# First attention of a two-layer Flamingo block: 1/sum of the softmax applied per head in the additions to x, another order of TensorE's unit, other PSUM banks

### What does this kernel compute?

```python
def _L0_xattn_ref(latents, context, Wq, Wk, Wv, Wo):
    hidden_states = jnp.concatenate([context, latents], axis=1)
    q = (latents @ Wq).reshape(b, q_len, 4, 8, 128)
    k = (hidden_states @ Wk).reshape(b, kv_len, 4, 128)
    v = (hidden_states @ Wv).reshape(b, kv_len, 4, 128)
    scores = jnp.einsum('bqhgd,bkhd->bhgqk', q, k) / math.sqrt(128)
    attn = jax.nn.softmax(scores, axis=-1)
    out = jnp.einsum('bhgqk,bkhd->bqhgd', attn, v)
    return out.reshape(b, q_len, 4096) @ Wo
...
x = x + jnp.tanh(g_xattn[0]) * _L0_xattn_ref(_layernorm(x), ctx_4096, ...)
x = x + jnp.tanh(g_ffn[0]) * _L0_ffn_ref(_layernorm(x), ...)
x = x + jnp.tanh(g_xattn[1]) * _L1_xattn_ref(_layernorm(x), ctx_4096, mask, ...)
x = x + jnp.tanh(g_ffn[1]) * _L1_ffn_ref(_layernorm(x), ...)
```

### What does the change do?

The probabilities are no longer multiplied by 1/sum. They are transposed as the exponential leaves them, from a buffer that is now double (by parity of the unit). GpSimd only doubles the context columns. `gain` holds tanh(gate)/sum for each of the four blocks, and the product with Wo is no longer summed over the two heads in PSUM: each head and half has its own group of three matmuls and its own addition to x, scaled by its gain. The third transpose chunk goes to the bank of the first, and the second half of the Wo product has the third transpose bank alone. TensorE's unit begins with the product with V; the transposes of the next unit are spread over the end of this one; the queries are projected four units ahead. The K and V projections use other banks and are split over two places of the unit.

```diff
-QLEAD = 3
+QLEAD = 4
...
-        prob = sb(r0, "prob", [P, 4, KVL0])
-        probn = sb(r0, "probn", [P, 4, NCH0 * P])
+        prob = sb(r0, "prob", [P, 2, 4, NCH0 * P])
         pT_hi = sb(r0, "pT_hi", [P, NCH0, 2 * SEQ], F32R)
         pT_lo = sb(r0, "pT_lo", [P, 2, 2 * SEQ], F32R)
         oT_hi = sb(r0, "oT_hi", [P, 2 * SEQ], F32R)
         oT_lo = sb(r0, "oT_lo", [P, 2 * SEQ], F32R)
         nmax = sb(r0, "nmax", [P, 4])
-        rsum = sb(r0, "rsum", [P, 4])
+        rsum = sb(r0, "rsum", [P, 2, 4])
         rinv = sb(r0, "rinv", [P, 4])
+        gain = sb(r0, "gain", [P, 4])
...
+        pT_bank, wo_bank = [bank_t[0], bank_t[1], bank_t[0]], [bank_b, bank_t[2]]
...
-        Q_PARTS = ((0,), (1,), (2, 3))
+        Q_PARTS = ((0, 1), (2, 3))
...
+        def pT_chunk(i, j, c):
+
+            return prob[:, i % 2, j, c * P:(c + 1) * P]
+
         def pe_pT(pe, g, i, chunks):
+
             for c in chunks:
                 if c == 0:
-                    pe.wait_ge(a_norm, per_g(4 * UNITS0, g) + 4 * i + 4)
+                    pe.wait_ge(a_exp, per_g(4 * UNITS0, g) + 4 * i + 4 + 2)
+                    if i:
+                        pe.wait_ge(a_tlo, per_g(3 * UNITS0, g) + 3 * i)
                 if c == 2:
                     pe.wait_ge(a_dup, per_g(UNITS0, g) + i + 1)
-                    pe.wait_ge(a_acc, per_g(2 * UNITS0, g) + 2 * i + 2)
+                    pe.wait_ge(a_tlo, per_g(3 * UNITS0, g) + 3 * i + 1)
                 for j in range(4):
-                    mm = pe.transpose(bank_t[c][:, j * P:(j + 1) * P], probn[:, j, c * P:(c + 1) * P], ident[:, :])
+                    mm = pe.transpose(pT_bank[c][:, j * P:(j + 1) * P], pT_chunk(i, j, c), ident[:, :])
                 mm.then_inc(a_t, 1)
 
...
-        def pe_wo(pe, g, i, c, last):
+        def pe_wo(pe, g, i, hh):
             par = (i // 4) % 2
-            if c == 0:
+            if hh == 0:
                 if i % 4 == 0:
                     pe.wait_ge(a_wo_lo, per_g(PAIRS0, g) + i // 4 + 1)
                 pe.wait_ge(a_olo, per_g(UNITS0, g) + i + 2)
-                pe.wait_ge(a_acc, per_g(2 * UNITS0, g) + 2 * i + 2)
-                if i in (11, 12, 13) and not last:
-                    pe.wait_ge(a_vTc, per_g(3, g) + 3 + i - 10)
-            dst = bank_b if c == 0 else bank_t[2]
-            for hh in range(2):
+            for c in range(TB):
+                pe.wait_ge(a_acc, per_g(4 * UNITS0, g) + 4 * i + 2 * hh + c + 1)
                 q0 = hh * SEQ + c * P
                 for n, (o, w) in enumerate(((oT_hi, wo_hi), (oT_hi, wo_lo), (oT_lo, wo_hi))):
-                    mm = pe.matmul(dst[:, :], o[:, q0:q0 + P], w[:, par, hh, :], start=hh == 0 and n == 0,
-                                   stop=hh == 1 and n == 2)
-            mm.then_inc(a_wo, 1)
+                    mm = pe.matmul(wo_bank[c][:, :], o[:, q0:q0 + P], w[:, par, hh, :], start=n == 0, stop=n == 2)
+                mm.then_inc(a_wo, 1)
 
...
-        k_bank = (bank_b, bank_o, bank_a)
-        v_bank = (bank_b, bank_a, bank_o)
+        kv_bank = (bank_a, bank_s[1], bank_o)
...
         def pe_unit0(pe, g, i, last):
 
             ahead = not (last and i + 2 >= UNITS0)
             blk = not (last and i + QLEAD >= UNITS0)
-            pe_pT(pe, g, i, (0, 1))
+            nxt = not (last and i + 1 >= UNITS0)
+            if i == 14 and not last:
+                pe.wait_ge(a_klo, per_g(3, g) + 4)
+            if i in (11, 12, 13) and not last:
+                pe.wait_ge(a_vTc, per_g(3, g) + 3 + i - 10)
+            pe_pv(pe, g, i)
             if blk:
                 if i == 14 and not last:
-                    pe.wait_ge(a_klo, per_g(3, g) + 4)
-                if i == 0:
-                    pe.wait_ge(a_vlo, per_g(3, g) + 3)
+                    pe.wait_ge(a_klo, per_g(3, g) + 5)
                 pe_q(pe, g, i + QLEAD, 0)
-            pe_pT(pe, g, i, (2,))
+            if ahead:
+                pe_scores(pe, g, i + 2, 0)
+                pe_scores(pe, g, i + 2, 1)
             if blk:
                 pe_q(pe, g, i + QLEAD, 1)
-            if i == 14 and not last:
-                pe.wait_ge(a_klo, per_g(3, g) + 6)
-            pe_pv(pe, g, i)
+            if ahead:
+                pe_scores(pe, g, i + 2, 2)
+                pe_scores(pe, g, i + 2, 3)
+            pe_wo(pe, g, i, 0)
+            if not last:
+                if i in (10, 11, 12):
+                    if i == 10:
+                        pe.wait_ge(a_wkv_lo, g + 2)
+                    pe_vT(pe, bank_o, i - 10)
+                if i in (13, 15):
+                    if i == 13:
+                        pe_k(pe, 2)
+                    else:
+                        pe_v(pe, 2)
+                    pe.wait_ge(a_qlo, per_g(UNITS0, g) + i + QLEAD + 1)
+                    if i == 13:
+                        pe_k(pe, 0)
+                    else:
+                        pe_v(pe, 0)
+            if nxt:
+                pe_pT(pe, g, i + 1, (0, 1))
             if last and i >= 14:
 
                 if i == 14:
...
                 else:
                     pe.wait_ge(l_lo, NT + 2)
                 pe_ln(pe, 1, i - 14, ln1_banks)
-            if blk:
-                pe_q(pe, g, i + QLEAD, 2)
-            if ahead:
-                pe_scores(pe, g, i + 2, 0)
-                pe_scores(pe, g, i + 2, 1)
-            pe_wo(pe, g, i, 0, last)
-            if ahead:
-                pe_scores(pe, g, i + 2, 2)
-                pe_scores(pe, g, i + 2, 3)
-            pe_wo(pe, g, i, 1, last)
-            if not last:
-                if i in (10, 11, 12):
-                    if i == 10:
-                        pe.wait_ge(a_wkv_lo, g + 2)
-                    pe.wait_ge(a_acc, per_g(2 * UNITS0, g) + 2 * i + 3)
-                    pe_vT(pe, bank_b, i - 10)
+            pe_wo(pe, g, i, 1)
+            if not last and i in (13, 15):
+                pe.wait_ge(a_exp, per_g(4 * UNITS0, g) + 4 * (i + 2) + 4 + 2)
                 if i == 13:
-                    pe.wait_ge(a_qlo, per_g(UNITS0, g) + i + QLEAD + 1)
-                    pe_k(pe, 2)
-                    pe.wait_ge(a_acc, per_g(2 * UNITS0, g) + 2 * i + 3)
-                    pe_k(pe, 0)
                     pe_k(pe, 1)
-                if i == 15:
-                    pe_v(pe, 2)
-                    pe.wait_ge(a_acc, per_g(2 * UNITS0, g) + 2 * i + 3)
-                    pe_v(pe, 0)
-                    pe.wait_ge(a_qlo, per_g(UNITS0, g) + i + QLEAD + 1)
+                else:
                     pe_v(pe, 1)
+            if nxt:
+                pe_pT(pe, g, i + 1, (2,))
 
...
         def ac_exp(ac, g, i, j):
             ac.wait_ge(a_max, per_g(4 * UNITS0, g) + 4 * i + j + 1)
-            ac.wait_ge(a_norm, per_g(4 * UNITS0, g) + 4 * i)
-            ac.wait_ge(a_dup, per_g(UNITS0, g) + i)
-            ac.activation(prob[:, j, :], bank_s[j % 2][:, 0:KVL0], ACT.Exp, bias=nmax[:, j:j + 1],
-                          accum_out=rsum[:, j:j + 1]).then_inc(a_exp, 1)
+            if j == 0 and i >= 2:
+                ac.wait_ge(a_t, per_g(3 * UNITS0, g) + 3 * (i - 1))
+                ac.wait_ge(a_gain, per_g(UNITS0, g) + i - 1)
+            ac.activation(prob[:, i % 2, j, 0:KVL0], bank_s[j % 2][:, 0:KVL0], ACT.Exp, bias=nmax[:, j:j + 1],
+                          accum_out=rsum[:, i % 2, j:j + 1]).then_inc(a_exp, 1)
 
...
+        def ac_pT(ac, g, i, c):
+            ac.wait_ge(a_t, per_g(3 * UNITS0, g) + 3 * i + c + 1)
+            ac.activation(pT_hi[:, c, :], pT_bank[c][:, :], ACT.Copy).then_inc(a_thi, 1)
+
         def ac_unit0(ac, g, i, last):
             ahead = not (last and i + 2 >= UNITS0)
             blk = not (last and i + QLEAD >= UNITS0)
+            nxt = not (last and i + 1 >= UNITS0)
             p = i // 4
-            for c in range(NCH0):
-                ac.wait_ge(a_t, per_g(3 * UNITS0, g) + 3 * i + c + 1)
-                ac.activation(pT_hi[:, c, :], bank_t[c][:, :], ACT.Copy).then_inc(a_thi, 1)
-
-                if c == 2 and i % 4 == 1 and not (last and p + 1 >= PAIRS0):
-                    ac_wo(ac, g, p + 1)
-                if c == 2 and i % 4 == 2 and not (last and p + 2 >= PAIRS0):
-                    ac_wq(ac, g, p + 2)
-                if c == 2 and i == 4 and not last:
+            ac.wait_ge(a_pv, per_g(UNITS0, g) + i + 1)
+            ac.activation(oT_hi[:, :], bank_o[:, :], ACT.Copy).then_inc(a_ohi, 1)
+            if i % 4 == 1 and not (last and p + 1 >= PAIRS0):
+                ac_wo(ac, g, p + 1)
+            if i % 4 == 2 and not (last and p + 2 >= PAIRS0):
+                ac_wq(ac, g, p + 2)
+            if last and i == 13:
+                ac.wait_ge(a_q, KV0 * UNITS0)
+                ac_gu(ac, 0, 0, 0, 0, 0)
+            if ahead:
+                ac_exp(ac, g, i + 2, 0)
+                ac_exp(ac, g, i + 2, 1)
+            if blk:
+                ac_q(ac, g, i + QLEAD)
+            if ahead:
+                ac_exp(ac, g, i + 2, 2)
+                ac_exp(ac, g, i + 2, 3)
+            if not last:
```

(197 more changed lines are left out.)

4 lines of the change are left out of this document (2 added, 2 removed).

### What did one profiled run look like?

One profiled execution on the slowest core, in us unless ns is written; L12 is line 12 of the kernel. 1 busy time (PEld: TensorE's weight loads), 2 busy tenths in 40 slices (PEclk: granted clock), 3 DMA queues, 4 the chain that ended last, 5 costly groups with the idle time before them and its releaser, 6 DMA issues.

```text
span 1725.1 us, 25445 instructions
## 1 busy us (share of the span) xinstructions
PE 1598.7 (93%) x8824; PEld 1366.5 (79%) x8824; DVE 1206.2 (70%) x1942; ACT 794.5 (46%) x1574; POOL 479.8 (28%) x312
## 2 busy tenths in 40 slices
PE   6889998999988998999799998899999999989999
PEld 5778777778777887778688787888888888877887
DVE  5788768787778867888841525788888888885232
ACT  3444444444444444444443333555545545544443
POOL 3121112121112111221244444445444544520000
PEclk8999999999999999999999999999999999999999
DMA  5000100001000000000023333011111201002222
GB/s 179 13 25 13 37 25 17 23 19 31 25 27 14 24 13 25 25 19 13 7 82 102 91 105 98 25 49 49 36 36 49 61 24 36 21 4 56 73 67 86
DMA packets 102480, 74.44 MB, mean 43 GB/s; under 512 B 33904, under 2 KB 89200, under 8 KB 102384
## 3 DMA queue, kind: packets, MB, share of 16 engines
q1 hardware_dynamic: 102384, 73.23, 14.4%
HBM read 71.12 MB, written 2.10 MB: 42 GB/s over the span
## 4 chain that ended last, share of the span: by engine, by line
PE 60%; DVE 18%; issue 13%; POOL 5%; ACT 3%; DVEq 0%; DMA 0%; SPq 0%; POOLq 0%; ACTq 0%
PE bank_a L438 12%; PE bank_s L438 6%; PE bank_b L522 6%; PE bank_s L478 5%; PE bank_t L522 5%; PE bank_o L438 5%; PE bank_t L489 5%; DVE probn L785 5%; PE bank_t L975 4%; PE bank_o L506 3%; PE bank_b L438 3%; DVE vw_lo L1516 2%; POOL q_rms L1620 2%; PE bank_b L975 1%; PE bank_t L1224 1%
## 5 line engine op out<-in xcount | busy, mean ns | idle before, releaser
L900 POOL TENSOR_TENSOR probn<-prob,rinv 128x512 f32<-128x512 f32 x64 | 68.4, 1068 | 673.4 <-DVE rinv L780 673.4
L663 ACT ACTIVATE prob<-bank_s,nmax 128x320 f32<-128x320 f32 x256 | 133.1, 525 | 188.5 <-DVE nmax L775 188.5
L785 DVE TENSOR_SCALAR probn<-prob,rinv 128x256 f32<-128x256 f32 x256 | 196.3, 826 | 2.3
L438 PE MATMUL bank_a<-xT_hi,wq_hi 128*128 128x512 f32 (+1 forms) x512 | 185.1, 361 | 1.9 <-DVE qT_lo L790 1.1
L438 PE MATMUL bank_a<-xT_hi,wq_lo 128*128 128x512 f32 (+1 forms) x512 | 173.8, 340 | 0.0
L438 PE MATMUL bank_a<-xT_lo,wq_hi 128*128 128x512 f32 (+1 forms) x512 | 173.1, 338 | 0.0
L715 ACT ACTIVATE pT_hi<-bank_t 128x512 fp32r<-128x512 f32 x192 | 107.7, 598 | 60.6 <-PE bank_t L489 60.4
L775 DVE TENSOR_REDUCE nmax<-bank_s 128x1 f32<-128x320 f32 x256 | 115.2, 484 | 5.2 <-PE bank_s L478 3.1
L813 DVE TENSOR_TENSOR pT_lo<-bank_t,pT_hi 128x512 fp32r<-128x512 f32 x128 | 82.4, 686 | 44.7 <-ACT pT_hi L715 44.7
L522 PE MATMUL bank_b<-wo_hi,oT_hi 128*128 128x512 f32 x128 | 56.2, 439 | 57.3 <-DVE oT_lo L830 51.9
L489 PE MATMUL bank_t<-ident,probn 128*128 128x128 f32 x768 | 105.9, 274 | 2.5 <-issue 2.3
(11 more groups left out here) (238 smaller groups left out, 4780.1 us busy)
## 6 DMA issues: line engine op xcount, KB each, us to landing
stage<-in_wq SPq DMA_DIRECT2D x16, 512.0 KB, 3.7
stage<-in_wo SPq DMA_DIRECT2D x16, 512.0 KB, 3.4
stage<-in_wq1T SPq DMA_DIRECT2D x16, 512.0 KB, 3.7
stage<-in_wo1T SPq DMA_DIRECT2D x16, 512.0 KB, 3.6
stage<-in_wg0T SPq DMA_DIRECT2D x22, 256.0 KB, 3.0
stage<-in_wu0T SPq DMA_DIRECT2D x22, 256.0 KB, 3.4
stage<-in_wd0T SPq DMA_DIRECT2D x22, 256.0 KB, 3.4
stage<-in_wg1T SPq DMA_DIRECT2D x28, 128.0 KB, 2.3
```

The lines of the kernel that those rows point to most:

```text
L438: mm = pe.matmul(out_ap, a(c), b(c), start=first and c == chunks[0] and n == 0, stop=last and c == chunks[-1] and n == len(passes) - 1)
L663: ac.activation(prob[:, j, :], bank_s[j % 2][:, 0:KVL0], ACT.Exp, bias=nmax[:, j:j + 1], accum_out=rsum[:, j:j + 1]).then_inc(a_exp, 1)
L785: ve.tensor_scalar(probn[:, j, 0:SEQ], prob[:, j, 0:SEQ], rinv[:, j:j + 1], None, ALU.mult).then_inc(a_norm, 1)
```

### How fast was the old version?

| what | value |
|---|---|
| time, median of 3 runs | 1725.06 us (1717.65 to 1730.06) |
| span of the profiled execution | 1725.1 us |
| TensorE busy, whole span | 1598.7 us (93%) |
| VectorE busy, whole span | 1206.2 us (70%) |
| ScalarE busy, whole span | 794.5 us (46%) |
| GpSimd busy, whole span | 479.8 us (28%) |
| 300 to 400 us: TensorE, VectorE, ScalarE, GpSimd busy | 89.86, 81.57, 46.21, 20.32 us |
| 300 to 400 us: granted TensorE clock, share of full speed | 0.95 |
| 400 to 500 us: TensorE busy, granted clock | 93.17 us, 0.98 |

### Did it help?

New time over old: 0.9713, so faster.

The kernel after takes 1676.14 us, median of 4 runs (1674.07 to 1677.57), against 1726.13 us for the kernel before beside it: a ratio of 0.9713, 95% interval 0.9685 to 0.9741. It is 50 us faster; 1679 us was forecast.

The account below looks back on a forecast made before the run. The prediction took TensorE to bound the first attention, with only its waits and clock able to give anything. 1725 us less 51 of waits and 18 from the clock, plus 23 of new waits, gave 1679 us, range 1652 to 1708.

Parts of the forecast that it names:

- The 51 us of waits for oT_lo: First attention: TensorE's output product waits for oT_lo 29 times, 50.7 us in all; these waits should go, 51 us less.
- 18 us from the clock: First attention: TensorE's granted clock, 0.95 as a mean from 300 to 400 us, should rise, saving an estimated 18 us.
- 69 us saved: First attention: the forecast's saving, made of 51 us of waits for oT_lo and 18 us from the clock.
- More matmuls ahead of the output product: TensorE's list: 12 query and 12 score matmuls before the output product, where 6 and 6 stood, give oT_lo more cover.
- 0.3 us of new wait in each unit, 19 us: Product with V, directly behind the third transpose: six matmuls (1.4 us) of cover leave 0.3 us wait in 64 units, 19 us.
- an addition queued in front of the third transpose's subtraction: VectorE's list: an addition of 0.75 us just before the third transpose's 0.69 us subtraction, part of the 0.3 us wait's reason.
- 4 us at the new K and V places: K and V projections at their new places in the unit: an estimated 4 us of new wait.
- 69 and 23: Forecast's two sides: 69 us saved (51 waits, 18 clock) against 23 us of new waits (19 third transpose, 4 K and V).

### Why was the prediction right?

**The cause.** Before the change, GpSimd's split of the next weight fell on VectorE's four normalising multiplications. One of them was held up as a whole, 0.34 us becoming up to 2.49 us; oT_lo, the low part of the product with V, stands behind them in VectorE's list and came late, and TensorE stood still and then ran at 1.2 GHz for a while. With only ScalarE's copy moved so that the split falls elsewhere, and every multiplication kept, the kernel before went from 1726.1 to 1645.7 us. ScalarE's copy itself was not the delay: where it stood ahead of the copy of the product with V, from 435.94 to 436.99 us, ScalarE then idled for 1.00 us until that product was ready. The change took the multiplications away and so ended the same collision: with the per-head scaling alone, in the old order, the kernel took 1653.5 us. The whole change took 1676.1 us, since its new order gives part back.

**The 51 us of waits for oT_lo.** The forecast said that they would go. Right: 51.9 us in 30 cases over the execution became 5.2 us in 2.

**18 us from the clock, and so 69 us saved.** The mechanism was right, the sum too small. With the split moved and all else kept, the kernel took 80.4 us less, not 69. The waits for oT_lo are 50.7 of these (51.9 us less the 1.2 left), and three more waits at the same matmul, for which the profile names no releaser ("issue"), are 5.4. That leaves 24 us for the clock and for what a restart costs beside it. The clock's part is an estimate: as a mean over the first attention it was 0.97, and 0.03 of 830 us is 25 us, against 1.00 with the split moved; both are rounded to a hundredth, so it lies between 17 and 29 us, and 18 is not shown to be wrong. The rows, of the kernel before, of the one with the split moved, and of the kernel after (the first number is the length of the stretch; then busy us of TensorE's matmuls, its weight loads, VectorE, ScalarE and GpSimd; the clock is third from the end):

```profile
40.00:870.00 830.00, 754.88 (x3864) 634.09 (x3863) 644.46 (x1063) 381.23 (x902) 152.43 (x101) 0.97 0.07 21
```

```profile
40.00:790.00 750.00, 731.30 (x3873) 619.42 (x3872) 578.11 (x1063) 380.49 (x903) 152.12 (x101) 1.00 0.08 24
```

```profile
40.00:816.00 776.00, 748.32 (x3866) 615.67 (x3865) 541.27 (x997) 372.93 (x900) 122.13 (x101) 0.99 0.07 23
```

**More matmuls ahead of the output product.** The forecast counted this as a help. It was not needed: with the scaling in the old order, and so with the old cover, TensorE waited 0.5 us for oT_lo. Nor does it help by itself. With the new order alone, the multiplications and the summed output product kept, the kernel took 1802.7 us: the wait only moved on, from the output product to the scores, which waited 76.9 us for the exponential. A longer cover for one result does not help when the next result in VectorE's list stands behind the same obstacle.

**0.3 us of new wait in each unit, 19 us.** The forecast had this wait behind the third transpose, which now stands directly before the product with V, and its size was about right. Putting it there in the otherwise old order, with the scaling, took the kernel from 1653.5 to 1670.5 us, 17 us. An undisturbed unit of the kernel after takes 10.80 us, where it took 10.44 or 10.57. The reason given for the wait was partly wrong. The forecast had an addition queued in front of the third transpose's subtraction. In the timeline of the kernel after, the columns being start, duration, engine, line and, in brackets, the idle time before:

```profile
390.90 0.60 PE L498 MATMUL bank_t<-ident,prob 128*128 128x128 f32 x4
391.16 0.74 DVE L833 SCALAR_TENSOR_TENSOR x_sb<-bank_b,gain,x_sb 128x512 f32<-128x512 f32 x1
...
391.26 0.48 PE L515 MATMUL bank_o<-pT_hi,v_hi 128*128 128x512 f32 x1
...
391.54 0.60 ACT L725 ACTIVATE pT_hi<-bank_t 128x512 fp32r<-128x512 f32 x1 [1.13 <-PE bank_t L498]
...
392.18 0.69 DVE L842 TENSOR_TENSOR pT_hi<-bank_t,pT_hi 64x512 fp32r<-64x512 f32 x1 [0.27 <-ACT pT_hi L725]
...
392.51 0.40 PE L515 MATMUL bank_o<-pT_hi,v_lo 128*128 128x512 f32 x1
...
392.93 0.50 PE L515 MATMUL bank_o<-pT_hi,v_hi 128*128 128x512 f32 x1
393.26 0.39 PE L515 MATMUL bank_o<-pT_hi,v_lo 128*128 128x512 f32 x1
```

The addition begins at 391.16 us and is over at 391.90, before the copy on ScalarE ends at 392.14. The subtraction waits for the copy alone, 0.27 us, and ends at 392.87; the seventh matmul begins at 392.93 us, where the rhythm of 0.23 us gave 392.74, and the next one 0.33 us behind it: 0.3 us in all. So the chain is the transpose, the copy of 0.60 us and the subtraction of 0.69 us, a little longer than the six matmuls that cover it. The weight load of this product shows it in 60 cases from 40 to 790 us, columns total us, times, longest:

```profile
PEld bank_o L515 <- DVE pT_hi L842: 34.5, 60, 3.4
```

In the old order, three query matmuls stood between.

**4 us at the new K and V places.** Not borne out as a cost of the places. The last six units of the second group, five of which hold its K and V work, take 80.5 us with the split moved and 84.9 us in the kernel after, but 85.0 us already with the scaling alone, where this work stands in its old places.

**What the forecast had no term for.** The scaling itself costs something: with it alone the kernel took 1653.5 us, 8 us more than with the split moved, and the K and V units just named show part of it. No run shows why. The other 6 us (1676.1 less 1670.5) belong to the rest of the new order. The traces put most of them at the end of the attention: from the start of its last product with V to the end of the span it is 867.1 us with the third transpose moved in the old order, and 872.6 us in the kernel after. There TensorE waits 2.6 us for oT_lo, which stands behind the statistics of the next layer norm in VectorE's list, and then runs at a granted clock of 0.50 from 807.1 to 809.5 us.

So 80 us were to be won and some 30 were given back (8, 17 and 6), where the forecast had 69 and 23. Both sides were too small and the errors partly cancel; that 1676 us lay within 3 us of 1679 is luck, that the collision's waits and the lower clock behind them went is not.

**The collision.** The Trainium skill, page "SBUF — State Buffer", section "Who interferes with whom", states that GpSimd and VectorE share one pair of ports as an exclusive lock for a whole instruction, that `tensor_scalar` can take the pair in its fast mode, and that an instruction of VectorE with at most one input in SBUF outside such a mode does not. The traces agree: the multiplication, from SBUF to SBUF, goes from 342 ns to as much as 2494, while the subtraction that makes oT_lo, with one input in PSUM and one in SBUF, stays at 0.69 us under a split of 2.40 us.

### What carries over to other kernels?

When one engine's instructions of the same shape have a median of 0.34 us and a maximum of 2.5 us, look in the timeline for what ran beside the long ones before rewriting anything; moving the other engine's work to a gap may be worth more than removing the victim, as it was here by 8 us against the scaling alone and by 30 us against the whole change. When a wait is to be hidden behind more work, follow the late engine's list one result further, to see who waits next. And a product should not follow its last operand's transpose directly: count the copy (0.60 us here) and the subtraction (0.69 us) between against the matmuls that cover them.

### What did the runs show that was not expected?

GpSimd's own multiplication of 1.04 us, which runs beside the four normalising multiplications in every unit, costs them time too: 2.02 us for four of 0.34 us, even with the split gone. In the old order hardly any of that lay on the path: a unit took 10.44 or 10.57 us with it, and 10.5 to 10.7 us with the scaling in place of the multiplications. With the new order and the multiplications kept, a unit without a split took 11.3 us, and this may be part of it; no run takes it away there.
